# Graph network, third layer: softmax denominators kept in the layout of the values instead of eight rows

### What is the reference?

```python
att = jnp.sum(qe * k_rel, axis=-1) * pri_e / SQRT_DK          # edges x 8 heads
seg_max = jax.ops.segment_max(att, edge_dst, num_segments=n)
att_exp = jnp.exp(att - seg_max[edge_dst])
denom = jax.ops.segment_sum(att_exp, edge_dst, num_segments=n)
alpha = att_exp / (denom[edge_dst] + 1e-16)
aggr = jax.ops.segment_sum(alpha[:, :, None] * msg, edge_dst, num_segments=n)
h_new = _typed_proj(jax.nn.gelu(aggr.reshape(n, HID), approximate=False), W_upd, b_upd, node_type)
out = layernorm(h_new + x) * ln_gamma[node_type] + ln_beta[node_type]
```

### What does the change do?

The scan of the denominators now reads the spread decay (PSUM bank 1) and the spread weights `aS`, both of 128 partitions, and its result has 128 partitions. ScalarE adds 1e-16 with a copy, VectorE takes the reciprocal of 128x512 elements, and the normalization reads that from SBUF. The two steps on PE that turned the denominators and turned their inverses back are gone. The places in the orders of all engines are new, and waits are moved to the new producers and readers.

```diff
-        mx = ...; ein = ...; eo = ...; den = view([H, 2, G])
-        rr = view([P, T, H]); rb = view([P, T, H, DK])
+        mx = ...; ein = ...; eo = ...; den = view([P, 2, G]); dg = view([P, G]); rd = view([P, G])
...
             def l2_den(g):                       # VectorE
                 b = g % 2
-                need(dve, E2["eo"], g)
-                need(dve, E2["dent"], g - 2)
+                need(dve, E2["ac"], g)
+                need(dve, E2["c"], g)
+                need(dve, E2["rb"], g - 2)
                 need(dve, E2["den"], g - 1)
-                nc.vector.tensor_tensor_scan(out=den[:, b, :], data0=eo[:, 1, :], data1=eo[:, 0, :],
+                nc.vector.tensor_tensor_scan(out=den[:, b, :], data0=bank[:, 1, :], data1=aS[:],
...
             def l2_rden(g):                      # VectorE
-                need(dve, E2["dent"], g)
-                need(dve, E2["rb"], g - 1)
-                own.step(nc.vector.tensor_scalar(rr[:], bank[:, 6, 0:T * H].rearrange("p (t h) -> p t h", t=T),
-                                                 1e-16, None, ALU.add))
-                nc.vector.reciprocal(rr[:], rr[:]).then_inc(E2["rden"].sem, 1)
+                need(dve, E2["rb"], g)
+                nc.vector.reciprocal(rd[:], dg[:]).then_inc(E2["rden"].sem, 1)
...
             def l2_divide(g):                    # VectorE
-                need(dve, E2["r"], g)
+                need(dve, E2["rden"], g)
-                nc.vector.tensor_tensor(out=nrm[:], in0=bank[:, 7, :], in1=agg2[:, g % 2, :], op=ALU.mult)...
+                nc.vector.tensor_tensor(out=nrm[:], in0=rd[:], in1=agg2[:, g % 2, :], op=ALU.mult)...
...
-            sweep(NGE, [(1, 0, l2_mask_src), (1, 0.516, l2_mask_dst), (1, 0.725, l2_mask_k), (1, 0.751, l2_mask_v),
-                        (1, 0.981, l2_prod), (1, 1.077, l2_max), (1, 1.198, l2_den), (1, 1.322, l2_rden),
-                        (1, 1.496, l2_va), (1, 1.655, l2_agg), (1, 1.672, l2_divide), (1, 1.954, l2_mask_upd),
-                        (1, 2.131, l2_sum), (1, 2.815, l2_shift3), (1, 3.049, l2_rows)])
+            sweep(NGE, [(1, 0, l2_mask_src), (1, 0.386, l2_mask_dst), (1, 0.54, l2_mask_k), (1, 1.186, l2_prod),
+                        (1, 1.269, l2_mask_v), (1, 1.324, l2_max), (1, 1.589, l2_va), (1, 1.606, l2_den),
+                        (1, 1.612, l2_agg), (1, 1.669, l2_rden), (1, 1.754, l2_divide), (1, 2.254, l2_mask_upd),
+                        (1, 2.444, l2_sum), (1, 3.021, l2_shift3), (1, 3.413, l2_rows)])
...
-            def l2_spread_rden(g):               # ScalarE
-                need(act, E2["rden"], g)
-                need(act, E2["r"], g - 1)
-                copy(rb[:], rr[:, :, :].unsqueeze(3).to_broadcast([P, T, H, DK]), E2["rb"])
+            def l2_guard(g):
+                need(act, E2["den"], g)
+                need(act, E2["rden"], g - 1)
+                copy(dg[:], den[:, g % 2, :], E2["rb"], ACT.Identity, bias=guard[:, 0:1])
...
-            def l2_dent(g):                      # TensorE
-                ...
-                for t in range(T):
-                    last = nc.tensor.matmul(bank[:, 6, t * H:(t + 1) * H], den[:, g % 2, t * P:(t + 1) * P], ident[0:H, 0:H], ...)
-            def l2_rden(g):
-                ...
-                for t in range(T):
-                    last = nc.tensor.transpose(bank[:, 7, t * P:(t + 1) * P], rb[:, t].rearrange("p h d -> p (h d)"), ident[:])
...
             def turn_d(g):
+                need(pe, E2["den"], g - 2)
             def l2_att(g):
-                need(pe, E2["nrm"], g - 1)
+                need(pe, E2["ein"], g - 1)
             def l2_affine(g):
+                need(pe, E2["ubgc"], g - 1)
             def l2_update(g):
-                need(pe, E2["rden"], g)
+                need(pe, E2["var3"], g - 1)
-            sweep(NGE, [(1, 0, turn_s), (1, 0.33, l2_key), (1, 0.344, turn_d), (1, 0.663, l2_value),
-                        (1, 0.804, l2_query), (1, 0.882, relate_k), (1, 1.174, l2_att), (1, 1.312, relate_v),
-                        (1, 1.46, spread_a), (1, 1.535, l2_dent), (1, 1.731, spread_c), (1, 1.763, l2_rden),
-                        (1, 2.052, l2_affine), (1, 2.27, l2_update)])
+            sweep(NGE, [(1, 0, turn_s), (1, 0.277, turn_d), (1, 0.477, l2_key), (1, 0.837, l2_query),
+                        (1, 1.115, l2_value), (1, 1.164, relate_k), (1, 1.348, l2_att), (1, 1.58, relate_v),
+                        (1, 1.738, spread_a), (1, 1.794, spread_c), (1, 2.337, l2_affine), (1, 2.349, l2_update)])
```

More of the change, by code:

```diff
@@ L141, in gnn @@
         ones1 = sb("ones1", [1, P]); ident16 = sb("ident16", [P, P], F16)
-        epsc = sb("epsc", [P, 1])
+        epsc = sb("epsc", [P, 1]); guard = sb("guard", [P, 1])
         third = sb("third", [KK, 3])
@@ L238, in gnn @@
         km = view([P, K, G]); vm = view([P, K, G]); qT = view([P, G]); prod = view([P, G])
-        mx = view([H, 2, G + 1]); ein = view([H, 2, G]); eo = view([H, 2, G]); den = view([H, 2, G])
-        rr = view([P, T, H]); rb = view([P, T, H, DK])
+        mx = view([H, 2, G + 1]); ein = view([H, 2, G]); eo = view([H, 2, G]); den = view([P, 2, G]); dg = view([P, G]); rd = view([P, G])
         aS = view([P, G]); vA = view([P, G]); agg2 = view([P, 2, G]); nrm = view([P, G]); gm = view([P, K, G])
@@ L353, in gnn @@
         N_REST = 16 * (len(REST) + len(REL))
-        N_CONST = 19
+        N_CONST = 20
         @block.sync
@@ L496, in load_x2e @@
                 sp.dma_start(x2r[:, g % 3], rows(x2e, g)).then_inc(x2_back.sem(g), 16)
-            sweep(NGE, [(1, 0, load_types), (1, 0.961, load_gate2), (1, 1.356, load_x2e)])
+            sweep(NGE, [(1, 0, load_types), (1, 1.443, load_gate2), (1, 3.414, load_x2e)])
             sp.wait_ge(Q["sent"].sem, 32)
@@ L514, in const @@
                 ins.then_inc(consts, 1)
-            for tile_, value in ((ident, 0.0), (ones1, 1.0), (epsc, EPS), (head, 1.0), (headT, 1.0), (Ra, 0.0), (Rm, 0.0),
+            for tile_, value in ((ident, 0.0), (ones1, 1.0), (epsc, EPS), (guard, 1e-16), (head, 1.0), (headT, 1.0), (Ra, 0.0), (Rm, 0.0),
                                  (zeros, 0.0), (mask, 1.0), (above, 1.0), (onesn, 1.0), (sentinel, -1)):
@@ L519, in _ @@
             const(nc.gpsimd.iota(cnt_i[:], pattern=[[1, NHI]], base=0, channel_multiplier=0))
-            pool.wait_ge(consts, 14)
+            pool.wait_ge(consts, 15)
             def select(buf, op, base, pattern, mult, fill):
@@ L529, in _ @@
             const(select(headT[:], ALU.is_ge, 0, [[1, P]], -DK, 0.0))
-            pool.wait_ge(consts, 18)
+            pool.wait_ge(consts, 19)
             select(head[:], ALU.is_ge, DK - 1, [[DK, H]], -1, 0.0)
@@ L610, in scatter_x3 @@
                     scatter(target, sidx[:, g, :], row2[:, g % 2], x3_scat.sem(g))
-            sweep(NGE, [(1, 0, gather_src2), (1, 0.394, gather_dst2), (1, 7.42, scatter_x3)])
+            sweep(NGE, [(1, 0, gather_src2), (1, 0.104, gather_dst2), (1, 7.048, scatter_x3)])
             third_done(pool)
@@ L980, in l2_divide @@
                 need(dve, E2["agg"], g)
-                need(dve, E2["r"], g)
+                need(dve, E2["rden"], g)
                 need(dve, E2["g"], g - 1)
-                nc.vector.tensor_tensor(out=nrm[:], in0=bank[:, 7, :], in1=agg2[:, g % 2, :], op=ALU.mult).then_inc(E2["nrm"].sem, 1)
+                nc.vector.tensor_tensor(out=nrm[:], in0=rd[:], in1=agg2[:, g % 2, :], op=ALU.mult).then_inc(E2["nrm"].sem, 1)
             def l2_mask_upd(g):
@@ L1229, in l2_exp @@
                 need(act, E2["ein"], g)
+                need(act, E2["a"], g - 1)
                 need(act, E2["c"], g - 1)
-                need(act, E2["den"], g - 1)
                 copy(eo[:], ein[:], E2["eo"], ACT.Exp)
@@ L1286, in l2_copy_v @@
                 copy(vm[:, 0, :], bank[:, 3, :], E2["cv"])
-            sweep(NGE, [(1, 0, l2_copy_s), (1, 0.254, l2_copy_k), (1, 0.461, l2_copy_d), (1, 0.855, l2_copy_v),
-                        (1, 0.964, l2_query), (1, 1.085, l2_exp), (1, 1.554, l2_weights), (1, 1.66, l2_spread_rden),
-                        (1, 1.861, l2_gelu), (1, 2.09, l2_gain), (1, 2.75, l2_std3), (1, 3.048, l2_norm3)])
+            sweep(NGE, [(1, 0, l2_copy_s), (1, 0.337, l2_copy_d), (1, 0.599, l2_copy_k), (1, 0.995, l2_query),
+                        (1, 1.123, l2_copy_v), (1, 1.516, l2_exp), (1, 1.601, l2_weights), (1, 1.915, l2_guard),
+                        (1, 2.169, l2_gelu), (1, 2.566, l2_gain), (1, 2.946, l2_std3), (1, 3.443, l2_norm3)])
             third_done(act)
@@ L1568, in spread_c @@
                 nc.tensor.matmul(bank[:, 1, :], headT[:], eo[:, 1, :], start=True, stop=True).then_inc(E2["c"].sem, 1)
-            def l2_dent(g):
-                need(pe, E2["den"], g)
-                need(pe, E2["var3"], g - 1)
-                pe.sem_inc(pe_turn, 1)
-                for t in range(T):
-                    last = nc.tensor.matmul(bank[:, 6, t * H:(t + 1) * H], den[:, g % 2, t * P:(t + 1) * P], ident[0:H, 0:H],
```

(8 more changed lines are left out.)

### What does the profiler show before the change?

One profiled execution on the slowest core, in us unless ns is written; L12 is line 12 of the kernel. 1 busy time (PEld: TensorE's weight loads), 2 busy tenths in 40 slices (PEclk: granted clock), 3 DMA queues, 4 the chain that ended last, 5 costly groups with the idle time before them and its releaser, 6 DMA issues. The chain is left out here.

```text
span 3831.9 us, 54284 instructions
## 1 busy us (share of the span) xinstructions
PE 3046.0 (79%) x12508; PEld 1723.8 (45%) x12508; DVE 2844.7 (74%) x10374; ACT 2041.1 (53%) x4310; POOL 2645.9 (69%) x2573
## 2 busy tenths in 40 slices
PE   6888888666758888869999999999999465555654
PEld 4666664222224555534444444444454243333432
DVE  8899998788877999976777677667777465555554
ACT  4677776454435555544444444444444365555553
POOL 7666664777777777765666666666665577777775
PEclk8899998667658999979999999999999666666566
DMA  5777775777777999972222222222222122222221
GB/s 188 235 243 244 245 245 200 223 236 236 231 238 243 323 328 336 340 271 71 58 74 78 68 81 81 71 82 75 81 84 67 36 48 47 48 48 48 47 47 34
DMA packets 407541, 572.70 MB, mean 149 GB/s; under 512 B 155859, under 2 KB 163623, under 8 KB 407223
## 3 DMA queue, kind: packets, MB, share of 16 engines
q1 hardware_dynamic: 325687, 432.74, 35.0%
q0 software_dynamic: 81536, 136.49, 12.6%
HBM read 327.51 MB, written 259.65 MB: 153 GB/s over the span
## 5 line engine op out<-in xcount | busy, mean ns | idle before, releaser
L536 POOL DMA_INDIRECT arena<-mem_h,idx x588 | 627.0, 1066 | 387.0 <-DVE n_out_mv L643 203.0
L1135 ACT ACTIVATE arena<-bank 128x512 f32<-128x512 f32 (+3 forms) x686 | 380.9, 574 | 503.8 <-PE bank L1434 187.4
L536 POOL DMA_INDIRECT arena<-in_xt,idx x392 | 398.9, 1018 | 192.0 <-issue 116.0
L542 POOL DMA_INDIRECT mem_h<-arena,sidx x392 | 398.2, 1016 | 181.2 <-issue 150.2
L1345 PE MATMUL bank<-ident,arena 128*128 128x128 f32 x1764 | 323.4, 314 | 250.9 <-ACT arena L1300 201.8
L536 POOL DMA_INDIRECT arena<-mem_x,arena x392 | 393.4, 1004 | 124.8 <-issue 122.7
L1345 PEld LDWEIGHTS bank<-ident,arena 128*128 128x128 f32 x1764 | 237.4, 160 | 413.0 <-ACT arena L1300 234.9
L1355 PE MATMUL bank<-W,arena 128*128 128x128 f32 x1960 | 401.1, 317 | 0.0
L906 DVE SCALAR_TENSOR_TENSOR arena<-arena 128x512 f32<-128x512 f32 (+1 forms) x490 | 311.5, 686 | 42.2 <-ACT arena L1135 42.2
L1355 PEld LDWEIGHTS bank<-W,arena 128*128 128x128 f32 x1960 | 312.6, 217 | 51.1 <-issue 50.4
L1135 ACT ACTIVATE arena<-arena 8x1024 f32<-8x1024 f32 x147 | 113.6, 773 | 413.9 <-DVE arena L949 297.8
(11 more groups left out here) (240 smaller groups left out, 7281.8 us busy)
## 6 DMA issues: line engine op xcount, KB each, us to landing
mem_h<-arena SPq DMA_DIRECT2D x196, 256.0 KB, 5.5
arena<-mem_x2n SPq DMA_DIRECT2D x196, 256.0 KB, 5.0
arena<-in_x SPq DMA_DIRECT2D x98, 256.0 KB
arena<-mem_gates SPq DMA_DIRECT2D x98, 256.0 KB, 5.2
mem_x2n<-arena SPq DMA_DIRECT2D x98, 256.0 KB
arena<-mem_h1e SPq DMA_DIRECT2D x98, 256.0 KB, 5.4
mem_h2n<-arena SPq DMA_DIRECT2D x98, 256.0 KB
arena<-mem_h2n SPq DMA_DIRECT2D x98, 256.0 KB
```

Source lines behind the costliest of these rows:

```text
L536: pool.indirect_dma_start(out=dst[:, t, :], out_offset=None, in_=table, in_offset=bass.IndirectOffsetOnAxis(ap=index[:, t:t + 1], axis=0), ...
L542: pool.indirect_dma_start(out=table, out_offset=bass.IndirectOffsetOnAxis(ap=index[:, t:t + 1], axis=0), in_=src[:, t, :], in_offset=None, ...
L1135: nc.scalar.activation(dst, src, func, **kw).then_inc(done.sem, 1)
```

### What were the times without the change?

| | us |
|---|---|
| Median of three runs (lowest, highest) | 3830.41 (3830.40, 3836.46) |
| Profiled execution, its time and its span | 3833.68, 3831.9 |
| PE, DVE, ACT, POOL busy over the span | 3046.0, 2844.7, 2041.1, 2645.9 |
| Turning of the denominators on PE, first start to last start, 49 groups | 1742.5 to 2992.3 |

### What was predicted before the run?

The prediction took TensorE to set the pace in the third layer, 49 groups long. It summed 83 + 7 - 15 = 75 us of gain and expected 3755 us, range 3715 to 3812.

### Faster or slower?

The edit saved 3.4% of the run time.

The changed kernel takes 3698.82 us in the median (3696.0 to 3703.28), beside 3830.4 us of the kernel before: a ratio of 0.9658, 95% interval 0.9639 to 0.9677, or 131.6 us less. The profiled execution's span is 3697.8 us, 134.1 us less than before.

A forecast was written before the change was run, and what follows sets the result against it.

The forecast's parts named there:

- 1.02 + 0.66 = 1.7 us a group: Third layer, PE: denominator-turning products (1.02 us) and four transposes back (0.66 us) leave the pace-setting path; 49 groups give 83 us.
- eight small products: Third layer, PE: the products that turn the denominators, 1.02 us a group after a wait of 0.22 us.
- may give back some clock too: Third layer, PE: fewer waits may restore clock, since a values' product after a longer wait took 5.49 us; no separate size given.
- 83 + 7 - 15: Third layer: 83 us of removed PE work, 7 us more not itemized, 15 us taken back for new PE waits; gain 75 us.
- up to about 105 us: Third layer, PE: upper size of the gain from the removed steps when their waits are counted, beside 83 us without.
- estimated at 3.5 us: Third layer, VectorE: reciprocal of 512 elements in each partition, 353 + 480 x 6.5 ns, 3.0 us more per group.
- The 15 us taken back for waits of TensorE on VectorE: Third layer: VectorE's little slack and longer reciprocal make PE wait about 0.3 us a group, reducing the gain.
- The way to a slower kernel: Third layer: PE waits for VectorE's masked inputs, drops to half clock; 27 us a group, near 3880 us; slower 0.08.

### Why was the prediction too cautious?

The direction and the reason were right: TensorE sets the pace of the third layer, the steps that left it were on its path, and the longer reciprocal fitted into VectorE's idle time. The forecast was 3755 us, a gain of 75; measured were 3698.8 us, a gain of 131.6 and less than the lower bound of 3715 us. The main cause of the gain is that TensorE no longer turns the denominators and turns their inverses back: with both steps put back into the changed kernel, unread and with nothing to wait for, it took 3791.4 us in place of 3698.8, 93 of the 131.6 us. With the 8-row products that turn the denominators alone put back it took 3763.3 us, half of the gain, and with the four transposes alone 3717.2 us.

**What the removed work is worth.** The prediction took 1.02 + 0.66 = 1.7 us a group from the two rows, 83 us. (What it calls eight small products are four products in eight records.) At full clock, putting both steps back lengthens an undisturbed group of the changed kernel (the length to which the shortest groups of the layer agree) from 23.26 to 24.54 us, 1.28 us or 61 us for the layer. The durations of pipelined products overlap: with the steps put back, the 0.95 us row of the 8-row products is followed 0.80 us later by the next product, and the 0.66 us row of the transposes 0.49 us later, together 1.3 us. Starts, not durations, give the cost. From the kernel before to the changed one the undisturbed group fell by 1.06 us, from 24.32 to 23.26, which is 51 us. This term was too high by 20 to 30 us.

**What the clock is worth.** This is the step that failed. The prediction said that fewer waits "may give back some clock too", but its sum of 83 + 7 - 15 leaves only 7 us for waits and clock together, and its "up to about 105 us" has no working (49 x 1.9 is 93). The undisturbed group of the kernel before took 24.32 us, so 1248.2 - 48 x 24.32 = 81 us of its third layer were waits and time at half clock. The changed kernel has practically neither: 0.6 us of waits, a granted clock of 1.00 where it was 0.95, and no group over 1 us longer than the others. The 51 and the 81 us make 132 of the layer's 136 us; the rest is in its first and last groups. The rows had the evidence: a group of 24.8 us, itself with a wait of 0.22 us and so not yet an undisturbed one, beside a mean of 26, with a product of 5.49 us behind a wait. The difference between the mean and an undisturbed group, times 49, was the term to write down.

**What made the clock fall.** The prediction blamed the waits alone. In the kernel before half clock does go with them: all 15 groups with 0.56 us or more of waits have a product at half clock, and only 1 of the 15 without a wait. A wait can do it by itself: 0.78 us put into every third group of the changed kernel, without any added work, was followed by half clock in 13 of 16 cases. But a wait is not needed. With both removed steps put back and practically no wait of TensorE (0.6 us in the layer), 18 of 48 groups were longer, with a large product that takes 4.44 us in place of 2.74, about 33 us in all. The 8-row products alone did it too (12 groups, clock 0.93 in a late stretch), the transposes alone did not (clock 1.00, 18 us, which is their own time). There the 8-row products stood between two other products of 8 rows, and in the kernel before they did not; how much of its 81 us they brought at their old place is not shown.

**What is left.** The remaining 39 us (131.6 - 93) lie between the changed kernel with both steps put back and the kernel before. Those two differ in the waits for the denominators and in the order of the steps. The waits of 24.2 us and the half clock behind them are of that size, but no run took them away from the kernel before by themselves: moving the turning later in its order only moved the wait to the exponentials (34.4 us of waits, 3856.5 us in all). So that share is argued, not shown.

**What VectorE pays.** The reciprocal of 512 elements was estimated at 3.5 us from the 8 and 32 element ones, and took 3.33 us. VectorE is now busy 118.4 of 130 us. The 15 us taken back for waits of TensorE on VectorE were not needed: they come to 0.6 us in the layer. The way to a slower kernel, TensorE waiting for masked inputs in each group, did not come about: TensorE is busy 99.8% of the time.

### What carries over to other kernels?

Where one engine sets the pace and its clock is granted in two levels, compare the shortest group of a stage with the mean one before summing durations: the difference is what waits and half clock cost, and a change that removes their cause wins it in addition to the work. Products of few rows and columns can cost TensorE more than their own time: put back into a dense stage, the 8-row products were followed by a large product at half clock in 12 of 48 groups. Work moved from the engine at its limit to one that is busy 70% of the time can be worth it even when it takes longer there: 3.3 us of reciprocal on VectorE bought 1.1 to 1.3 us of TensorE in each group and a steady clock.

### What did the runs show of the hardware?

TensorE fell to half clock (1.2 of 2.4 GHz) for part of a large product with no idle time at all in front of it, behind 0.8 us of short 8-row products that stood between two 8-row products of 512 columns: the query product took 4.17 to 5.49 us in 12 groups in place of 2.84. The same sequence in each group gave a granted clock of 1.00 early in the layer and 0.93 late in it, so that a short look at such a stage can mislead. A wait of 0.78 us had a price of 1.0, 2.7 or 4.3 us. Put into every group it was followed by half clock in 15 of 48, put into every third in 13 of 16; why is open.

VectorE's reciprocal took 3327 ns for 128x512 fp32 elements, 4.8 times the 693 ns of a product of two tensors of that shape. The Trainium skill, page "VectorE: DVE Perf Modes", section "Walkthrough: the 8-slice pipeline in each mode", says that the reciprocal is an iterative divide with a repeat count of 8. The trace agrees in kind, that an element takes several times as long: from the 353 ns for 32 elements and the 3327 ns for 512 it is 2974 / 480 = 6.2 ns for each element, where the product of two tensors takes 693 / 512 = 1.35 ns, a factor of 4.6. The repeat count itself no run shows.
